# Cross-attention and a ternary feed-forward on eight cores: loads regrouped, high parts moved to ScalarE, first tiles reordered

## The chip, the cores and the metric

The kernel runs on all eight cores of one Trainium2 chip, each core on one element of the batch, with no exchange between them. Its time is in microseconds (us) on the device, of the slowest core, lower being better. Engines are called PE (TensorE, matmuls), DVE (VectorE), ACT (ScalarE), POOL (GpSimd) and SP (SyncE, which here only issues DMAs).

## The reference

For each batch element, x is 56 rows of 128 numbers and the context 1500 rows of 128.

```
xn  = layernorm(x);  xn = stable_layernorm(xn, g_in)
q   = xn @ Wq                         # 16 heads of 64, scaled by 1/8
k,v = split(context @ Wkv), one null key and value put in front
sim = q k^T  (16 x 56 x 1501);  attn = softmax(sim)
out = (attn v) @ Wo;  x = x + stable_layernorm(out, g_out)
y   = layernorm(x), rounded to int8 steps; weights rounded to -1, 0, 1
x   = x + down(silu(gate(y)) * up(y)), with its input rounded as well
```

## The kernel before, in words

Keys and values are never formed. Each head's query is multiplied by that head's key weights ("key queries", qk), so that the scores are qk times the transposed context ctxT. In the same way the probabilities are multiplied by the context itself, and the result by the value weights. The 16 heads times 56 rows are 896 rows, cut into seven tiles of 128 (t = 0 to 6). A tile's scores fill three PSUM banks of 512 columns (the third holds 476 and the null key's). Two tiles of scores fit in PSUM.

For accuracy each fp32 factor is split in a high and a low part: qk and ctxT into fp32r pairs, probabilities and context into fp16 pairs. A product is then three matmuls (L896 to L898 for scores, L963 to L965 for the context sums).

The life of a tile: PE writes the scores (score_tile); DVE reduces their negated maximum (L613) and adds a constant (L624, or L628 where the maximum is taken bank by bank); ACT exponentiates (exp, L462). Then the probabilities get their parts in the tile `halves`. Before the change ACT casts the high part of bank 0 (first_high_part, L471), DVE those of banks 1 and 2 in one instruction (high_parts, L646). Low parts are differences: POOL makes banks 0 and 2 (L387), DVE bank 1 (L655); for tile 0 POOL makes bank 2 alone and DVE 0 and 1. SP sends each bank through a transposing DMA to pT (L333), tile after tile and bank after bank, each waiting for its parts. PE multiplies pT by the parts of the context (context_sum) and spreads the inverse sums over rows (spread_sums); DVE multiplies the two (drain_attn, L680). Tile 6 is transposed on PE (turn, L911) and not by DMA. values_of(g) and project(g) apply the value and output weights by groups of heads.

Each engine executes its instructions in the written order, with semaphores between engines; the orders are written out by hand at the end of each engine's block. keep_warm(n, bank) issues n matmuls of ones by ones, 256 columns wide, into a PSUM bank whose content is not used.

At the start x comes by a DMA from ACT's queue (L495), and the pair of columns g_in and null key by a second one (L496). SP issues all other loads in the order wqk_0, ctxT_0, wqk_1, ctxT_1, wqk_2, context, wv, wo, ffn and two small ones (L337 to L346). The joint weights wqk hold the query and key weights of 2, 2 and 4 pairs of heads. DVE and POOL norm x, PE transposes it (L1007), DVE multiplies it by g_in (xnT, L711) and PE forms the queries in three pieces (queries(n), L865). ACT and DVE copy them out of PSUM, each a half (copy_queries, L444 and L581), PE forms the key queries in four pieces (key_queries, L879), and ACT or DVE casts their high part (high_queries, L450 and L587) and DVE the low part (L592). high_ctxT and low_ctxT do the same for the transposed context by banks. The context's own parts need a scale from the sum of its squares: ACT sums (L437), PE totals (square_total, L933), DVE and POOL make the scale (context_square L601, L367), POOL the high parts of the context (L373) and DVE the low parts (low_context(n), L607).

Of the kernel before, what the change touches and what calls it, by code (L numbers as in the profile page):

```python
# [14 lines left out]
P = 128  # L15
# [22 lines left out]

PROBS = 3
# [29 lines left out]
WARM, WARM_X, WARM_Q, WARM_NORM, WARM_HIDDEN = 22, 3, 3, 32, 20  # L69


def build(nc, a, out):

    with ExitStack() as stack:
# [16 lines left out]
        columns = sb("columns", [P, 2])  # L91
        gin, null_key = columns[:, 0:1], columns[:, 1:2]
        wqk = [sb(f"wqk_{n}", [P, p1 - p0, 2, P]) for n, (p0, p1) in enumerate(PIECES)]
# [85 lines left out]
        columns_loaded = sem("columns_loaded")  # L179
# [141 lines left out]
        def _(sp):  # L321
            def transposed(t, b):

                i = t % HALVES
                if b == 0:
# [14 lines left out]
            sp.dma_start(wqk[2][:], a["wqk_2"]).then_inc(wqk_loaded[2], 16)  # L340
# [16 lines left out]
        def _(pool):  # L357
# [19 lines left out]
            def low_part(t, b):  # L377
                i = t % HALVES
                pool.wait_ge(exp_done, exps(t, b))
                if b == 0:  # L380
                    pool.wait_ge(pads_cleared, 1)
# [46 lines left out]
        def _(act):  # L428
# [66 lines left out]
            act.dma_start(xin[0:N, :], a["x"]).then_inc(x_loaded, 16)  # L495
            act.dma_start(columns[:], a["columns"]).then_inc(columns_loaded, 16)  # L496
# [5 lines left out]
            high_queries(0)  # L502
            copy_queries(1)
            high_ctxT(2)
# [9 lines left out]
            first_high_part(1)  # L514
            high_queries(3)
            repeat_inverses(0)
            for t in range(2, TILES - 1):
                exp(t, 0)
                first_high_part(t)
# [29 lines left out]
        def _(dve):  # L549
# [88 lines left out]
            def high_parts(t):  # L638

# [3 lines left out]
                if t >= HALVES:  # L643
                    for b in range(1, BANKS):
# [474 lines left out]
```

## Time and profile before

| what | value |
|---|---|
| median of 3 runs | 81.06 us (80.87 to 82.32) |
| profiled execution, its own time | 80.78 us |
| its span on the slowest core, core 4 | 79.4 us |
| spans of the other cores | 77.4 to 79.0 us |
| busy on core 4: PE, DVE, ACT, POOL | 63.0, 48.9, 31.8, 28.2 us |
| DMA queue of SP | 9.24 MB, 55.1% of 16 engines' span |
| chain that ended last, shares | PE 40%, DVE 28%, issue 12%, DMA 8%, ACT 5% |

The span runs from the first to the last instruction; 1.38 us of the profiled execution's time lie outside it. The shares are averages over stages with different limits. The clock that PE was granted changes along the span between full speed (2.4 GHz) and half of it.

### The profile page before, as it was taken

The page shows a single profiled execution, that of the slowest core. Times are in us where ns is not written, and L with a number is a line of the kernel's source. Part 1 is how long each engine was busy: PE and PEld are TensorE (multiplying, and loading weights), DVE is VectorE, ACT ScalarE, POOL GpSimd, SP SyncE. Part 2 cuts the span into 40 slices and gives each one's busy share as a digit, 9 for nine tenths or more (in the row PEclk, how much of TensorE's full clock was granted, in tenths as well). Part 3 has the DMA queues.
Part 4 walks back from the last instruction along what each step waited for, and adds up shares of the span by engine and source line. Part 5 has one row for each costly group of instructions (what it writes and reads, how often), then busy time and mean ns, then how long its engine had stood idle before and what let it go on. Part 6 is the DMA issues. An engine that isn't in the chain of part 4 may idle for free.

```text
span 79.4 us, 1875 instructions; the slowest of 8 cores (77.4 to 79.4 us)
## 1 busy us (share of the span) xinstructions
PE 63.0 (79%) x550; PEld 51.8 (65%) x550; DVE 48.9 (62%) x122; ACT 31.8 (40%) x75; POOL 28.2 (36%) x40
## 2 busy tenths in 40 slices
PE   2973498999973895269999999599898999947650
PEld 2651476888942884167998989479687976825430
DVE  0051177287369899998589989864701066776840
ACT  0700035282499226615829386569220208004010
POOL 4202000000291992970947749280098100220000
PEclk9999555558999999995799999999999999999999
DMA  0598989993000695699196999999300000000000
GB/s 0 150 174 277 334 243 358 292 312 135 0 4 8 132 185 93 123 185 194 29 191 103 209 177 197 179 181 158 68 4 8 0 0 0 0 0 0 0 8 14
DMA packets 20669, 9.38 MB, mean 118 GB/s; under 512 B 19340, under 2 KB 19508, under 8 KB 20660
## 3 DMA queue, kind: packets, MB, share of 16 engines
q1 hardware_dynamic: 20446, 9.24, 55.1%
q8 instruction: 5, 0.08, 0.5%
q10 hardware_dynamic: 214, 0.03, 0.4%
q14 instruction: 4, 0.03, 0.2%
HBM read 4.52 MB, written 0.03 MB: 57 GB/s over the span
## 4 chain that ended last, share of the span: by engine, by line
PE 40%; DVE 28%; issue 12%; DMA 8%; ACT 5%; DVEq 1%; ACTq 1%
DVE part_neg L613 9%; DMA columns<-in_columns 8%; PE scores L896 5%; PE scores L897 4%; PE scores L898 4%; DVE halves L646 4%; DVE ctx_parts L607 3%; ACT probs L462 3%; PE scores L911 2%; PE scores L987 2%; PE attn L963 2%; PE scores L998 2%; PE attn L965 2%; PE attn L964 2%; PE attn L879 1%
## 5 line engine op out<-in xcount | busy, mean ns | idle before, releaser
L387 POOL TENSOR_TENSOR halves<-probs,halves 128x512 f16<-128x512 f32 x11 | 15.6, 1422 | 10.6 <-DVE halves L646 9.0
L462 ACT ACTIVATE probs<-scores,neg_max 128x1501 f32<-128x1501 f32 (+2 forms) x11 | 11.6, 1055 | 8.8 <-DVE neg_max L624 6.9
L963 PE MATMUL attn<-pT,ctx_parts 128*128 128x128 f16 x72 | 12.5, 219 | 3.0 <-DVE ctx_parts L607 3.0
L613 DVE TENSOR_REDUCE part_neg<-scores 128x1 f32<-128x1501 f32 (+2 forms) x11 | 12.6, 1149 | 1.6 <-PE scores L901 1.3
L856 PE MATMUL attn<-ones 128*128 128x256 bf16 x80 | 11.5, 305 | 1.5 <-DVE ones L697 1.5
L965 PE MATMUL attn<-pT,ctx_parts 128*128 128x128 f16 x72 | 12.5, 219 | 0.0
L964 PE MATMUL attn<-pT,ctx_parts 128*128 128x128 f16 x72 | 12.5, 219 | 0.0
L896 PE MATMUL scores<-ctxT_hi,qk_hi 128*128 128x512 f32 (+1 forms) x21 | 10.5, 502 | 1.0 <-DVE qk_lo L592 0.5
L856 PEld LDWEIGHTS attn<-ones 128*128 128x128 bf16 x80 | 8.4, 110 | 3.7 <-issue 1.9
L897 PE MATMUL scores<-ctxT_lo,qk_hi 128*128 128x512 f32 (+1 forms) x21 | 9.5, 453 | 0.0
L898 PE MATMUL scores<-ctxT_hi,qk_lo 128*128 128x512 f32 (+1 forms) x21 | 9.4, 450 | 0.0
L963 PEld LDWEIGHTS attn<-pT,ctx_parts 128*128 128x128 f16 x72 | 7.1, 99 | 3.5 <-issue 3.3
L964 PEld LDWEIGHTS attn<-pT,ctx_parts 128*128 128x128 f16 x72 | 7.0, 98 | 0.0
L965 PEld LDWEIGHTS attn<-pT,ctx_parts 128*128 128x128 f16 x72 | 7.0, 98 | 0.0
L896 PEld LDWEIGHTS scores<-ctxT_hi,qk_hi 128*128 128x128 f32 x21 | 4.8, 227 | 2.3 <-issue 1.6
L367 POOL TENSOR_TENSOR ctx_scale<-ctx_square,minus_half 128x1 f32<-128x1 f32 x1 | 0.6, 567 | 14.9 <-DVE ctx_square L601 14.9
L655 DVE TENSOR_TENSOR halves<-probs,halves 128x512 f16<-128x512 f32 x7 | 5.4, 769 | 0.6
L363 POOL TENSOR_TENSOR rstd<-var_eps,minus_half 56x1 f32<-56x1 f32 x3 | 1.7, 553 | 11.0 <-DVE var_eps L784 6.0
L898 PEld LDWEIGHTS scores<-ctxT_hi,qk_lo 128*128 128x128 f32 x21 | 4.8, 228 | 1.1
L897 PEld LDWEIGHTS scores<-ctxT_lo,qk_hi 128*128 128x128 f32 x21 | 4.8, 229 | 0.6
L487 ACT COPY spread<-side 128x128 f32<-128x128 f32 x7 | 1.9, 267 | 7.8 <-PE side L926 7.7
L646 DVE CAST halves<-probs 128x1024 f16<-128x1024 f32 x6 | 4.1, 691 | 0.5 <-issue 0.5
(146 smaller groups left out, 115.9 us busy)
## 6 DMA issues: line engine op xcount, KB each, us to landing
ctx<-in_ctx SPq DMA_DIRECT2D x1, 768.0 KB, 10.7
ffn<-in_ffn SPq DMA_DIRECT2D x1, 768.0 KB, 14.4
wqk<-in_wqk SPq DMA_DIRECT2D x2, 256.0 KB, 5.2
ctxT<-in_ctxT SPq DMA_DIRECT2D x1, 512.0 KB, 6.6
wqk<-in_wqk SPq DMA_DIRECT2D x1, 512.0 KB, 8.3
wv<-in_wv SPq DMA_DIRECT2D x1, 512.0 KB, 11.9
wo<-in_wo SPq DMA_DIRECT2D x1, 512.0 KB, 13.3
pT<-halves SPq DMA_TRANSPOSE x18, 3.3
```

The costliest lines, as they stand in the source:

```text
L387: pool.tensor_tensor(halves[:, i, b, 1, :], probs[:, t % PROBS, b * BANK:(b + 1) * BANK], halves[:, i, b, 0, :], ALU.subtract).then_inc(lo ...
L462: nc.scalar.activation(probs[:, t % PROBS, b0 * BANK:c1], score_span(t, (b0, b1)), ACT.Exp, bias=neg_max[:, t:t + 1], accum_out=part_sum[: ...
L613: dve.tensor_reduce(part_neg[:, t, n:n + 1], score_span(t, (b0, b1)), AX.X, ALU.max, negate=True).then_inc(maxima_found, 1)
L646: dve.tensor_copy(halves[:, i, 1:, 0, :], probs[:, t % PROBS, BANK:].rearrange("p (b n) -> p b n", n=BANK)).then_inc(hi_ready, 1)
L655: dve.tensor_tensor(halves[:, i, b, 1, :], probs[:, t % PROBS, b * BANK:(b + 1) * BANK], halves[:, i, b, 0, :], ALU.subtract).then_inc(vec ...
L856: nc.tensor.matmul(bank[:, 0:2 * P], warm[:, 0:P], warm, start=True, stop=True)
L896: nc.tensor.matmul(dst, qk_hi[:, rows], ctxT_hi[:, keys], start=True, stop=False)
L897: nc.tensor.matmul(dst, qk_hi[:, rows], ctxT_lo[:, keys], start=False, stop=False)
L898: last = nc.tensor.matmul(dst, qk_lo[:, rows], ctxT_hi[:, keys], start=False, stop=True)
L963: nc.tensor.matmul(dst, ctx_parts[:, 0, c, :], pT[:, b, 0, i, rows], start=(c == 0), stop=False)
L964: nc.tensor.matmul(dst, ctx_parts[:, 0, c, :], pT[:, b, 1, i, rows], start=False, stop=False)
L965: last = nc.tensor.matmul(dst, ctx_parts[:, 1, c, :], pT[:, b, 0, i, rows], start=False, stop=(c == CHUNKS - 1))
```

## The change

1. x leaves ACT's queue and is issued first on SP's. g_in and the null key no longer have a DMA: they are the first 2 of 64 columns (the rest zeros) put in front of wqk_0, and come with it in one DMA into the tile `head`. The multiply by g_in waits for that load.
2. ACT casts the high parts of banks 0 and 1 in one instruction (first_high_parts, which waits for the exponential of bank 1), DVE only that of bank 2 (last_high_part). Low parts and transposes of bank 1 wait accordingly.
3. The orders of DVE, ACT and PE are rewritten for the first four tiles: queries(1) behind the first bank of scores, eight more warm-up matmuls ahead of that bank, the total of squares ahead of the last bank of tile 1, the third copy of the queries within tile 1's maxima, low_context(0) behind tile 2's maxima, context_sum(0) in two pieces around tile 4's scores.
4. values_of(0) goes ahead of tile 6's turns on PE, and its copy on ACT behind the first exponential of tile 6.

```
+            sp.dma_start(xin[0:N, :], a["x"]).then_inc(x_loaded, 16)
             for n, cols in enumerate(LOADS):
-                sp.dma_start(wqk[n][:], a[f"wqk_{n}"]).then_inc(wqk_loaded[n], 16)
+                sp.dma_start(head[:] if n == 0 else wqk[n].rearrange("p k e n -> p (k e n)"), a[f"wqk_{n}"]).then_inc(wqk_loaded[n], 16)
...
-            def first_high_part(t):
+            def first_high_parts(t):
                 i = t % HALVES
-                act.wait_ge(exp_done, exps(t, 0))
+                act.wait_ge(exp_done, exps(t, 1))
                 if t >= HALVES:
-                    act.wait_ge(pT_landed[i][0], 16 * landings(t - HALVES))
-                nc.scalar.copy(halves[:, i, 0, 0, :], probs[:, t % PROBS, 0:BANK]).then_inc(first_hi_ready, 1)
+                    for b in range(BANKS - 1):
+                        act.wait_ge(pT_landed[i][b], 16 * landings(t - HALVES))
+                nc.scalar.copy(halves[:, i, 0:BANKS - 1, 0, :],
+                               probs[:, t % PROBS, 0:(BANKS - 1) * BANK].rearrange("p (b n) -> p b n", n=BANK)
+                               ).then_inc(first_hi_ready, 1)
...
-            act.dma_start(xin[0:N, :], a["x"]).then_inc(x_loaded, 16)
-            act.dma_start(columns[:], a["columns"]).then_inc(columns_loaded, 16)
...
             high_queries(0)
+            high_ctxT(2)
             copy_queries(1)
-            high_ctxT(2)
             high_queries(1)
             sum_squares(0)
             sum_squares(1)
             exp(0, 0)
-            first_high_part(0)
             copy_queries(2)
             exp(0, 1)
+            first_high_parts(0)
             exp(0, 2)
             exp(1, 0)
...
-            for b in range(BANKS):
-                exp(TILES - 1, b)
+            exp(TILES - 1, 0)
+            copy_values(0)
+            exp(TILES - 1, 1)
+            exp(TILES - 1, 2)
             repeat_inverses(5)
+            turned_high(TILES - 1, 0)
             copy_spread(4)
-            for b in range(BANKS):
-                turned_high(TILES - 1, b)
-            copy_values(0)
+            turned_high(TILES - 1, 1)
+            turned_high(TILES - 1, 2)
...
-                dve.tensor_copy(halves[:, i, 1:, 0, :],
-                                probs[:, t % PROBS, BANK:].rearrange("p (b n) -> p b n", n=BANK)).then_inc(hi_ready, 1)
+                dve.tensor_copy(halves[:, i, BANKS - 1, 0, :], probs[:, t % PROBS, (BANKS - 1) * BANK:]
+                                ).then_inc(hi_ready, 1)
...
             low_queries(0)
+            low_ctxT(1)
             copy_queries(1)
-            low_ctxT(1)
             low_ctxT(2)
             low_queries(1)
             maxima(0)
+            context_square()
             maximum(1, 0)
-            context_square()
             maximum(1, 1)
             low_maximum(1)
+            copy_queries(2)
             maximum(1, 2)
             row_maximum(1)
             low_part(0, 0)
-            copy_queries(2)
-            high_parts(0)
-            low_part(0, 1)
             high_queries(2)
             low_queries(2)
-            low_context(0)
+            low_part(0, 1)
+            last_high_part(0)
             sum_rows(0)
             invert_sums(0)
             maxima(2)
+            low_context(0)
             low_context(1)
-            high_parts(1)
+            low_queries(3)
+            last_high_part(1)
             low_part(1, 1)
             invert_sums(1)
             low_context(2)
-            low_queries(3)
             invert_scale()
             maxima(3)
-            drain_attn(0)
             for t in range(2, TILES - 1):
-                high_parts(t)
+                last_high_part(t)
                 low_part(t, 1)
                 invert_sums(t)
+                drain_attn(t - 2)
...
             key_queries(0)
+            keep_warm(WARM_K, scores[:, 2])
+            score_tile(0, (0,))
             queries(1)
-            score_tile(0, (0,))
+            score_tile(0, (1,))
             key_queries(1)
-            score_tile(0, (1, 2))
-            score_tile(1)
+            score_tile(0, (2,))
+            score_tile(1, (0, 1))
             square_total()
+            score_tile(1, (2,))
             queries(2)
-            score_tile(2, (0, 1))
             key_queries(2)
             key_queries(3)
-            score_tile(2, (2,))
+            score_tile(2)
             score_tile(3)
-            context_sum(0)
+            context_sum(0, (0, 1))
             spread_sums(0)
             score_tile(4)
+            context_sum(0, (2,))
             spread_sums(1)
...
+            values_of(0)
             for b in range(BANKS):
                 turn(TILES - 1, b)
             spread_sums(4)
             context_sum(4)
-            values_of(0)
```

## Rows read from the trace of the kernel before

**Rows 1.** Page: granted TensorE clock, tenths of full speed in 40 equal slices.
```profile
PEclk9999555558999999995799999999999999999999
```

**Rows 2.** Chain of waits of core 4: start us, length us, what.
```profile
1.74 6.53 DMA columns<-in_columns
...
10.07 0.64 PE attn L856 x3
10.71 1.15 PE attn L879 x4
...
12.93 0.76 PE scores L896
...
25.96 0.66 issue
...
55.55 0.34 PE scores L982 x4
55.88 0.42 PE scores L987 x8
```

**Rows 3.** Timeline of core 4, first 13 us: start, length, engine, line, what, idle before.
```profile
1.53 0.42 SPq L339 DMA_DIRECT2D ctxT<-in_ctxT  x1
...
4.28 0.28 DVE L699 BATCH_NORM_STATS2 stats<-xin 56x6 f32<-56x128 f32 x1 [2.96 <-DMA xin<-in_x]
...
6.95 0.24 PE L1007 MATMUL side<-identity,xw 56*128 56x56 f32 x1 [1.39 <-DVE xw L707]
...
8.44 0.28 DVE L711 TENSOR_SCALAR xnT<-side,columns 128x56 f32<-128x56 f32 x1 [1.63 <-DMA columns<-in_columns]
```

**Rows 4.** Lines L338 (first two wqk loads) and L339 (ctxT loads): issue to landing.
```profile
DMA to landing us min/median/max: 3.5/5.2/6.9
...
DMA to landing us min/median/max: 6.6/6.8/7.0
```

**Rows 5.** Timeline of core 2, first 10 us.
```profile
3.31 0.29 DVE L699 BATCH_NORM_STATS2 stats<-xin 56x6 f32<-56x128 f32 x1 [1.98 <-DMA xin<-in_x]
...
6.26 0.35 PE L1007 MATMUL side<-identity,xw 56*128 56x56 f32 x1
```

**Rows 6.** Windows of core 4: length, busy PE, PEld, DVE, ACT, POOL; clock; DMA share, GB/s.
```profile
36.00:38.00 2.00, 2.00 (x6) 1.61 (x5) 1.70 (x5) 1.29 (x1) 0.37 (x1) 0.50 0.96 179
...
42.00:52.00 10.00, 9.02 (x100) 7.99 (x98) 9.16 (x18) 6.70 (x17) 6.60 (x7) 1.00 0.94 179
```

**Rows 7.** Timeline of core 4, DVE, 19 to 36.5 us.
```profile
19.02 0.21 DVE L628 TENSOR_SCALAR neg_max<-part_neg,low_neg 128x1 f32<-128x1 f32 x1 [0.18 <-DVE part_neg L613]
...
21.05 0.16 DVE L601 TENSOR_SCALAR ctx_square<-attn 128x1 f32<-128x1 f32 x1 [1.20 <-PE attn L933]
...
24.68 0.40 DVE L581 TENSOR_SCALAR q<-side 64x224 f32<-64x224 f32 x1
...
25.10 0.69 DVE L646 CAST halves<-probs 128x1024 f16<-128x1024 f32 x1
...
27.20 0.97 DVE L607 SCALAR_TENSOR_TENSOR ctx_parts<-ctx,ctx_scale,ctx_parts 128x512 f16<-128x512 f32 x1
...
30.26 0.15 DVE L624 TENSOR_SCALAR neg_max<-part_neg 128x1 f32<-128x1 f32 x1
...
36.29 0.15 DVE L624 TENSOR_SCALAR neg_max<-part_neg 128x1 f32<-128x1 f32 x1
```

**Rows 8.** Groups by form: line engine op, form, count | busy, mean ns | idle before.
```profile
L471 ACT CAST halves<-probs 128x512 f16<-128x512 f32 x6 | 3.7, 620 | 0.7
L437 ACT ACTIVATE squares<-ctxT 128x1024 f32<-128x1024 f32 x1 | 1.1, 1063 | 0.0
```

**Rows 9.** Timeline of core 4, PE, from 41 us on.
```profile
41.20 0.47 PE L896 MATMUL scores<-ctxT_hi,qk_hi 128*128 128x512 f32 x1
...
51.38 0.63 PE L911 MATMUL scores<-identity,probs 128*128 128x128 f32 x4 [0.98 <-ACT probs L462]
...
56.88 0.47 PE L982 MATMUL scores<-null_row,null_value 1*64 1x168 f32 x4 [0.30 <-ACT values L493]
```

More of the change, by code:

```diff
@@ L37 @@
 PIECE_OF_KEY = (0, 1, 2, 2)
+COLUMNS = 64
 PROBS = 3
@@ L90, in build @@
         gout = sb("gout", [P, D])
-        columns = sb("columns", [P, 2])
-        gin, null_key = columns[:, 0:1], columns[:, 1:2]
-        wqk = [sb(f"wqk_{n}", [P, p1 - p0, 2, P]) for n, (p0, p1) in enumerate(PIECES)]
+        head = sb("head", [P, COLUMNS + PIECES[0][1] * 2 * P])
+        gin, null_key = head[:, 0:1], head[:, 1:2]
+        wqk = [head[:, COLUMNS:].rearrange("p (k e n) -> p k e n", e=2, n=P)]
+        wqk += [sb(f"wqk_{n}", [P, p1 - p0, 2, P])[:] for n, (p0, p1) in enumerate(PIECES) if n > 0]
         wv = sb("wv", [P, H, DH])
@@ L324, in transposed @@
                 i = t % HALVES
-                if b == 0:
+                if b < BANKS - 1:
                     sp.wait_ge(first_hi_ready, t + 1)
@@ L636, in maxima, with last_high_part @@
                 row_maximum(t)
-            def high_parts(t):
+            def last_high_part(t):
                 i = t % HALVES
@@ L643, in high_parts @@
                 if t >= HALVES:
-                    for b in range(1, BANKS):
-                        dve.wait_ge(pT_landed[i][b], 16 * landings(t - HALVES))
-                dve.tensor_copy(halves[:, i, 1:, 0, :],
-                                probs[:, t % PROBS, BANK:].rearrange("p (b n) -> p b n", n=BANK)).then_inc(hi_ready, 1)
+                    dve.wait_ge(pT_landed[i][BANKS - 1], 16 * landings(t - HALVES))
+                dve.tensor_copy(halves[:, i, BANKS - 1, 0, :], probs[:, t % PROBS, (BANKS - 1) * BANK:]
+                                ).then_inc(hi_ready, 1)
             def low_part(t, b):
                 i = t % HALVES
-                if b == 0:
+                if b < BANKS - 1:
                     dve.wait_ge(first_hi_ready, t + 1)
@@ L708, in _ @@
                               ).then_inc(xw_ready, 1)
-            dve.wait_ge(columns_loaded, 16)
+            dve.wait_ge(wqk_loaded[0], 16)
             dve.wait_ge(xT_filled, 1)
@@ L941, in weight_total, with context_sum @@
                 nc.tensor.matmul(weights_col, ones[:], wabs[:], start=True, stop=True).then_inc(weights_total, 1)
-            def context_sum(t):
+            def context_sum(t, banks=range(BANKS)):
                 dst = attn_bank[t][:, 0:P]
@@ L953, in context_sum @@
                     pe.wait_ge(exp_done, exps(5, 0))
-                for b in range(BANKS):
+                for b in banks:
                     if t == 0:
@@ L966, in context_sum @@
                                                 stop=(c == CHUNKS - 1))
-                last.then_inc(attn_ready, 1)
+                if banks[-1] == BANKS - 1:
+                    last.then_inc(attn_ready, 1)
             def values_of(g):
@@ L1091 @@
     shared = {
-        "columns": np.stack([np.asarray(L0_xattn_g_in), np.tile(null_kv[0], 2)], axis=1),
-        **{f"wqk_{n}": wqk[:, p0:p1] for n, (p0, p1) in enumerate(PIECES)},
+        **{f"wqk_{n}": wqk[:, p0:p1].reshape(P, -1) for n, (p0, p1) in enumerate(PIECES)},
         "wv": Wkv[:, H * DH:].reshape(D, H, DH),
@@ L1102 @@
     }
+    columns = np.zeros((P, COLUMNS), f32)
+    columns[:, 0], columns[:, 1] = np.asarray(L0_xattn_g_in), np.tile(null_kv[0], 2)
+    shared["wqk_0"] = np.concatenate([columns, shared["wqk_0"]], axis=1)
     in_maps = []
```

13 lines of the change are left out of this document (5 added, 8 removed).

## The prediction

> **What bounds the kernel now.** I read the page first. Its row of granted TensorE clock is the one to look at: nines until 8 us, fives until about 18, nines again, and a dip near 36 [rows 1]. So PE runs at 1.2 GHz twice. Next the chain of waits, in order of time. It opens with one transfer: the columns (g_in), issued on ScalarE's queue at 1.74 us, took 6.53 us [rows 2]. Third, the timeline of the first 13 us: x let the statistics start at 4.28, its transpose ran at 6.95, and the multiply by g_in started at 8.44 after 1.63 us of waiting for the columns [rows 3]. Fourth, VectorE's timeline from 19 to 36 us. Here DVE is nearly always busy, and one number after another (the negated maximum of tile 0 at 19.02, of tile 2 at 30.26, of tile 3 at 36.29) sets when ScalarE may exponentiate [rows 7]. Last, PE from 41.20 on: in 42 to 52 us it is busy 9.02 of 10, and the missing 0.98 is exactly the idle time ahead of the turns at 51.38 [rows 6, 9]. From tile 4's scores on PE is therefore the bound and DVE follows it; before, DVE is, and before 19 us a slow PE and late data are.
>
> The sum is made on core 4, against the profiled execution: span 79.4, 1.38 us around it, 80.78 together. The median of the three runs, 81.06, is 0.28 above; I add that at the end.
>
> **1. Start.** Two DMAs leave ScalarE's queue and one is added to SP's, ahead of all. On core 4 x took from the start of the span to 4.28; on core 2 its statistics began at 3.31 and the transpose at 6.26, by then held up by the 22 warm-up matmuls and not by x [rows 3, 5]. With x at the head of the queue I take core 2's numbers: transpose at 6.26, 0.35 long, multiply at 6.6, if g_in is there. g_in now arrives with the first weights. Of the two wqk loads before, the faster took 3.5 us from issue [rows 4]; issued one slot later (about 1.5) and one eighth larger, it lands near 5.3: no wait. So 8.44 becomes 6.6: **-1.8**. Ends: x as late as on core 4 gives multiply at 7.2 to 7.3 (-1.2); a faster x gains nothing, the warm-ups hold. Cost of the move: SP's first issue slot (0.42 busy, about 0.47 apart) [rows 3]. Every later load is issued 0.47 later, and the head brings 32 KB more. The first ctxT load, issued at 1.53, took 6.6 (the columns' landing at 8.27 fits it) [rows 2 to 4], thus landed at 8.1, and now at about 8.7. DVE wants it at about 8.4, so this costs 0 to 0.3; the q copies cover the rest, and PE's own work covers the later loads.
>
> The Trainium skill ("DMA: Bandwidth & Descriptors", section "Issuing engines are not separate DMA queues") says that DMAs from different engines end up on the same 16 DMA engines and interleave, and that issuing on several engines at once saves only issue time. By that rule x gains nothing from its new place, and the sum would have -1.2 here. The trace is with the rule for the columns: issued on the other queue 0.2 us after the ctxT load, they took 6.53 us where it took 6.6 [rows 2, 4]. For x it leaves it open, as 3.31 and 4.28 on two cores show [rows 3, 5].
>
> **2. First tile, to the maximum of tile 0** (10.58 us from 8.44 to 19.02) [rows 3, 7]. Order: queries(1) now follows the first bank of scores, and eight warm-ups stand before it. They are 8/3 of the three warm-ups that took 0.64 at 1.2 GHz [rows 2], so 1.7 us there, 0.85 at 2.4. The hole they fill (end of the key queries, about 11.86, to the first scores at 12.93 [rows 2]) is 1.07. If PE keeps 2.4 GHz they are free, the scores of tile 0 take half the time, and the stage is then limited by DVE (two low parts of ctxT, three reductions): first scores at about 10.3, the second key queries at 12.8, their parts at 13.8, and some 2.5 for the reductions and their combination, 16.3. That is 9.7 after 6.6, so -0.9. If the clock is lost, the warm-ups stand 0.6 us in the way, against 0.1 saved elsewhere: +0.5. All of PE's gaps after 5.6 us shrink, but on the slowest of eight cores I expect the loss still. I take **+0.5**, ends -0.9 and +0.9.
>
> **3. Maximum of tile 0 to that of tile 2** (19.02 to 30.26, 11.24 us) [rows 7]. Removed from DVE's path: the idle 1.20 ahead of the context's scale, since its total now stands before tile 1's last bank on PE and is taken before tile 1's maxima; the copy of the queries, 0.40, which moves into a time when DVE waits for PE anyway; low_context(0), 0.97, moved behind tile 2's maxima [rows 7]; and the 0.66 in which DVE waited for the late key queries [rows 2]. That is 3.23. Added: low_part(0, 0) now waits for ScalarE's cast of two banks after exp(0, 1). A cast of one is 0.62 and an activation of 1024 columns 1.06 [rows 8], so DVE waits 0 to 1.06; I take 0.5, half, since exp(0, 1) ends about as DVE arrives. And in tile 1's maxima DVE now waits for queries(2), queued on PE behind tile 1's scores, with the last reduction behind that wait: 0.5, between 0 and 1.0. The high parts took 0.69 for 1024 columns, and low_part waited for them [rows 7]; a cast of 512 is half of that by my estimate, and DVE's low_part doesn't wait for it: -0.4. In this stage the wait for ScalarE stands in its place, so I leave it out. **-2.2**; ends -3.2 and -0.7.
>
> **4. Tile 2 to tile 3** (30.26 to 36.29) [rows 7]. low_context(0) has come in, +0.97; high_parts has shrunk, -0.4. **+0.6**.
>
> **5. Tile 3's maximum to the turns** (36.29 to 51.38) [rows 7, 9]. Scores of tile 5 start at 41.20, 4.91 after that maximum, because PE crossed 36 to 38 us at a clock of 0.50 [rows 6] and because context_sum(0), waiting for the last low context, stood ahead of tile 4's scores. Now only two of its banks do. The earliest possible is the exponential behind it, about 2.2 after the maximum. A loss of the clock for a time like that before (the five and seven of rows 1, some 3.4 us at half speed, 1.7 lost) makes it 3.9: -1.0, with 0.1 for the high parts; more of the 0.4 that DVE saves per tile doesn't show, since PE has no gap there. Without the loss it is -2.7, of which some 0.6 goes again, as DVE then bounds the last two tiles: -2.1. I take **-1.1**. ScalarE's longer cast (+0.43 a tile) lies in its idle time: it waits for each maximum.
>
> **6. Tail.** values_of(0), from 55.55 to 56.30 [rows 2], moves into the idle 0.98 ahead of the turns [rows 9]: 0.75 comes off PE. values_of(1) no longer waits for its copy: from 56.30 to 56.88 [rows 2, 9], 0.58. ScalarE's copy, within that 0.58 and so some 0.3 long, now stands between exp(6, 0) and exp(6, 1) and delays the later turns: +0.3. **-1.0**, ends -0.4 and -1.3. After that, drains and norm are as before.
>
> Sum: -1.8 + 0.5 - 2.2 + 0.6 - 1.1 - 1.0 = -5.0. 80.78 - 5.0 = 75.8, and with 0.28, **76.1 us**.
>
> **The rivals.**
> A: the clock stays up on every core. Steps 2 and 5 then give -0.9 and -2.1: 73.7. For it: shorter gaps from 6 to 13 us. Against it: the record lost it on this core at 8 us and again at 36, with DVE as the bound in between, and that it still is. Chance 0.18.
> B: DVE trades its work for waits. It waits the full 1.06 for ScalarE's cast and 1.0 for queries(2) and gets little else back, so step 3 is -0.7 where it was -2.2 (+1.5), and the tail gives half (+0.5): 78.1. For it: the new waits are for engines that are busy themselves. Against it: their work on tile 0 moves forward together with DVE's. Chance 0.20.
> C: the queue rule holds and the early gain is given back: x comes as before (-1.2 in step 1), ctxT and all later loads are 0.5 late and DVE waits for them, step 3 is -0.7 and step 5 is 0, because PE still runs slowly through tile 4's scores. -1.2 + 0.9 - 0.7 + 0.6 + 0 - 0.4 = -0.8: 80.3. Chance 0.15.
> D: slower. PE's clock falls near 8 us and does not rise for long, although PE is busy. Before, it stayed down from 8 to 18 us with PE hardly pausing [rows 1, 2], so work alone doesn't bring it back at once. From about 11 us to tile 4's scores PE has four tiles (some 2.2 each at full clock, as from 41.20), and some 5.6 for queries, key queries (1.15 for four at half clock [rows 2]), totals and two banks of context_sum(0): 14.4. At half clock that is 28.8, and tile 4 begins at 40. From there to tile 5's scores is one tile of scores and one of context, 4.6 (two such took 41.20 to 50.40 [rows 9]), and 0.6 for the rest of context_sum(0): 45.2 in place of 41.20, and the time is 81.06 + 4.0 - 1.0 = 84.1. It decides (over 82.7) once the clock stays down until about 37 us; before it was 18 [rows 1]. Chance 0.07.
> Forecast 0.40.
>
> **How the numbers follow.** The likeliest case with its bounds is 74.8 to 77.6. The whole range is 73.2 to 80.0: it holds nearly all of A, all of B and the lower third of C. Left out are D, 0.07, two thirds of C, 0.10, and 0.03 of A. Two per cent, that is 79.4 and 82.7, is about what a measurement can tell from no change. Faster: 0.18 + 0.40 + 0.20 = 0.78. Same is C, 0.15, and slower D, 0.07.
>
> **What would show it.** Step 1: the multiply by g_in at about 6.6 us, waiting for PE and for no DMA. Step 2: three warm-ups in 0.33 us and not 0.64, and the maximum of tile 0 at 16 to 17.9. Step 3: no idle time ahead of the context's scale, and 9.0 us to the maximum of tile 2; under B, DVE's low parts wait for ScalarE's cast. Step 5: scores of tile 5 four us or less after tile 3's maximum. Step 6: no gap between values_of(0) and the turns over 0.3 us. The prediction fails if DVE's new waits exceed 2 us, or if the clock is lost for longer than before.

## The result, and the profile after

The changed kernel takes **76.5 us** (median of 4 runs, 76.12 to 76.73) against 81.09 of the kernel before in the same series (80.87 to 82.32). The ratio is 0.943, with a 95% interval from 0.938 to 0.948. 76.1 was predicted. That the total came out so close is luck: two errors of opposite sign nearly cancelled, so the stages are worth more than the sum. In some executions some cores show a lower granted clock and the time is longer by up to some per cent; such executions are in the medians and ranges, and ratios and their intervals leave them out.

The profiled execution took 76.45 us; its slowest core is core 2, with a span of 74.9. The table sets it against core 4 of before. "Max of tile n" is the start of the instruction that completes the negated maximum.

| stage | before (core 4) | after (core 2) | difference | predicted |
|---|---|---|---|---|
| start to multiply by g_in | 8.44 | 6.64 | -1.80 | -1.8 |
| to max of tile 0 | 10.58 | 9.62 | -0.96 | +0.5 |
| to max of tile 2 | 11.24 | 9.67 | -1.57 | -2.2 |
| to max of tile 3 | 6.03 | 6.24 | +0.21 | +0.6 |
| to the turns | 15.09 | 15.23 | +0.14 | -1.1 |
| to the result | 25.50 | 24.64 | -0.86 | -1.0 |
| to the end of the span | 2.52 | 2.86 | +0.34 | 0 |

First the granted clock, from the page:

```profile
PEclk9999999999857999995699999999999999999999
```

Against [rows 1], the fives from 8 to 18 us are gone. Two short dips are left, near 20 to 23 and 34 to 37 us (this page is core 1's, with a span of 74.8; core 2 has the first alone). By windows of one microsecond no core of the changed kernel loses the clock before 18 us, and seven lose it between 18 and 23; of the kernel before, all eight lost it between 8 and 12.

The start is read from the timeline of core 2 (start, length, engine, line, what, idle before):

```profile
1.07 0.45 SPq L339 DMA_DIRECT2D xin<-in_x  x1
...
1.99 0.41 SPq L342 DMA_DIRECT2D ctxT<-in_ctxT  x1
...
2.86 0.28 DVE L703 BATCH_NORM_STATS2 stats<-xin 56x6 f32<-56x128 f32 x1 [1.52 <-DMA xin<-in_x]
...
6.26 0.27 PE L1011 MATMUL side<-identity,xw 56*128 56x56 f32 x1
...
6.64 0.27 DVE L715 TENSOR_SCALAR xnT<-side,head 128x56 f32<-128x56 f32 x1 [1.26 <-PE side L1011]
...
8.68 0.43 DVE L575 CAST ctxT_hi<-ctxT 128x512 fp32r<-128x512 f32 x1 [0.47 <-DMA ctxT<-in_ctxT]
```

The multiply by g_in waits for PE's transpose and no longer for the columns [rows 3]. The first ctxT load, issued at 1.99 where it was at 1.53, lands at 8.6, and DVE waits 0.47 us for it: the delay that the extra DMA at the head of the queue passes on. On four cores it lands in time and DVE does not wait.

DVE of core 2 from 12 to 36 us, which answers to [rows 7]:

```profile
13.94 1.28 DVE L619 TENSOR_REDUCE part_neg<-scores 128x1 f32<-128x512 f32 x2
...
16.26 0.21 DVE L634 TENSOR_SCALAR neg_max<-part_neg,low_neg 128x1 f32<-128x1 f32 x1 [0.17 <-DVE part_neg L619]
16.39 0.15 DVE L607 TENSOR_SCALAR ctx_square<-attn 128x1 f32<-128x1 f32 x1
...
20.28 0.69 DVE L659 TENSOR_TENSOR halves<-probs,halves 128x512 f16<-128x512 f32 x1 [0.33 <-ACT halves L475]
...
24.10 1.72 DVE L619 TENSOR_REDUCE part_neg<-scores 128x1 f32<-128x1501 f32 x1 [1.30 <-PE scores L904]
25.93 0.15 DVE L630 TENSOR_SCALAR neg_max<-part_neg 128x1 f32<-128x1 f32 x1
...
32.17 0.15 DVE L630 TENSOR_SCALAR neg_max<-part_neg 128x1 f32<-128x1 f32 x1
...
33.36 0.33 DVE L684 SCALAR_TENSOR_TENSOR attnT<-attn,inv_ctx,spread 128x128 f32<-128x128 f32 x1
33.60 1.71 DVE L619 TENSOR_REDUCE part_neg<-scores 128x1 f32<-128x1501 f32 x1
35.42 0.15 DVE L630 TENSOR_SCALAR neg_max<-part_neg 128x1 f32<-128x1 f32 x1
```

The idle 1.20 ahead of the context's scale is gone, and the new wait for ScalarE's cast is 0.33 us. But the maxima of tile 2 now wait 1.30 us for PE's scores, which were formed while the clock was low (mean 0.59 from 20 to 24 us). The feared wait of DVE for queries(2) did not come; it is PE that waits for DVE's copy of them:

```profile
19.12 0.45 PE L882 MATMUL attn<-q,wqk 128*128 128x112 f32 x2 [1.19 <-DVE q L587]
```

The clock of core 2 falls behind this wait. Core 5 has the same wait (1.17) and keeps its clock, so the wait alone does not decide it.

PE of the same core from 32 us to the turns has three idle times ahead of an instruction:

```profile
33.94 0.22 PE L966 MATMUL attn<-pT,ctx_parts 128*128 128x128 f16 x1 [2.11 <-DVE attnT L684]
...
41.10 0.22 PE L966 MATMUL attn<-pT,ctx_parts 128*128 128x128 f16 x1 [1.16 <-DMA pT<-halves]
...
47.40 0.63 PE L914 MATMUL scores<-identity,probs 128*128 128x128 f32 x4 [0.26 <-ACT probs L464]
```

The last answers to the 0.98 of [rows 9]. The first is a wait for drain_attn(0): context_sum(1) writes the PSUM bank that context_sum(0) wrote, so it needs DVE to have read it, and that drain stands in the new order behind the work on tile 2's parts. The second is a wait for a transposed tile. The chain of waits has it as one long piece:

```profile
34.82 6.15 DMA pT<-halves
```

It issued at 34.82 and landed at 40.97. The median of the 18 transposing DMAs is 3.4 us.

What did each of the two cost? All eight cores wait 2.1 to 2.3 us for the drain. On cores 0, 2, 3 and 4, which keep the clock, the scores of tile 5 start 3.75 us after tile 3's maximum, where it was 4.91 before, and on cores 0, 3 and 4, where no transposed tile is late enough to hold PE, the stage to the turns takes 13.9 to 14.2 us: 0.9 to 1.2 less than before. A wait as long stood ahead of context_sum(0) in the kernel before, for DVE's last low context:

```profile
34.34 0.22 PE L963 MATMUL attn<-pT,ctx_parts 128*128 128x128 f16 x1 [2.13 <-DVE ctx_parts L607]
```

So by its length the wait for the drain takes nothing from these cores that they had before. What the slow cores lost is something else: the clock on four of them, 1.16 us for a transposed tile on core 2.

On cores 1, 5, 6 and 7 the clock falls behind the wait. Core 1, PE's timeline and then windows (length, busy PE, PEld, DVE, ACT, POOL; clock; DMA share, GB/s):

```profile
33.64 0.27 PE L966 MATMUL attn<-pT,ctx_parts 128*128 128x128 f16 x1 [2.10 <-DVE attnT L684]
```

```profile
32.00:34.00 2.00, 0.36 (x4) 0.39 (x5) 1.98 (x6) 1.60 (x2) 1.39 (x1) 0.87 0.93 177
34.00:36.00 2.00, 2.00 (x22) 2.00 (x20) 1.80 (x3) 1.92 (x5) 0.90 (x3) 0.50 0.89 169
```

PE did 0.36 us of work in 32 to 34 us, then came back at half the clock. Core 2 did less in the same stretch and kept it:

```profile
32.00:34.00 2.00, 0.06 (x2) 0.09 (x3) 1.87 (x7) 1.42 (x2) 1.09 (x1) 1.00 1.01 187
```

On those four cores tile 4's maximum to tile 5's takes 6.3 to 6.4 us, on the other four 4.9. Core 2 keeps the clock and pays at the next tile, 5.75 us where the others need 4.4 to 4.7. Either way about 1.4 us are gone, and the spans meet: 74.8 for core 1, 74.9 for core 2. The three cores that paid neither have spans of 72.8 to 73.3.

### The profile page after: what moved, and what is told of

Its sections match the earlier page's. It is cut to its first block, busy times and chain, and to the rows that moved or that the text cites. A ratio compares the mean times of both kernels' runs of the same rounds, so it can differ in the third digit from the quotient of the medians.

```text
span 74.8 us, 1887 instructions; the slowest of 8 cores (72.8 to 74.9 us)
## 1 busy us (share of the span) xinstructions
PE 62.2 (83%) x558; PEld 51.1 (68%) x558; DVE 47.5 (63%) x122; ACT 34.1 (46%) x75; POOL 26.3 (35%) x40
## 4 chain that ended last, share of the span: by engine, by line
PE 52%; DVE 27%; issue 12%; ACT 4%; DVEq 1%; ACTq 0%
DVE part_neg L619 10%; PE attn L859 7%; PE scores L899 5%; PE attn L966 4%; PE attn L968 4%; PE attn L967 4%; PE scores L900 4%; PE scores L901 4%; PE scores L1002 2%; DVE ctx_parts L613 2%; PE scores L991 2%; PE scores L914 2%; PE side L882 2%; PE attn L882 2%; PE scores L868 1%
## 5 line engine op out<-in xcount | busy, mean ns | idle before, releaser
L389 POOL TENSOR_TENSOR halves<-probs,halves 128x512 f16<-128x512 f32 x11 | 14.2, 1288 | 12.9 <-DVE halves L650 10.6
L966 PE MATMUL attn<-pT,ctx_parts 128*128 128x128 f16 x72 | 13.9, 232 | 2.9 <-DVE attnT L684 2.1
L967 PE MATMUL attn<-pT,ctx_parts 128*128 128x128 f16 x72 | 13.9, 232 | 0.0
L968 PE MATMUL attn<-pT,ctx_parts 128*128 128x128 f16 x72 | 13.8, 232 | 0.0
L966 PEld LDWEIGHTS attn<-pT,ctx_parts 128*128 128x128 f16 x72 | 7.6, 106 | 3.4 <-issue 3.2
L899 PE MATMUL scores<-ctxT_hi,qk_hi 128*128 128x512 f32 (+1 forms) x21 | 9.6, 459 | 0.3 <-DVE qk_lo L598 0.2
L900 PE MATMUL scores<-ctxT_lo,qk_hi 128*128 128x512 f32 (+1 forms) x21 | 8.8, 421 | 0.0
L901 PE MATMUL scores<-ctxT_hi,qk_lo 128*128 128x512 f32 (+1 forms) x21 | 8.7, 413 | 0.0
L967 PEld LDWEIGHTS attn<-pT,ctx_parts 128*128 128x128 f16 x72 | 7.5, 105 | 0.0
L968 PEld LDWEIGHTS attn<-pT,ctx_parts 128*128 128x128 f16 x72 | 7.5, 105 | 0.0
L475 ACT CAST halves<-probs 128x1024 f16<-128x1024 f32 x6 | 6.3, 1046 | 0.8 <-ACT probs L464 0.6
L899 PEld LDWEIGHTS scores<-ctxT_hi,qk_hi 128*128 128x128 f32 x21 | 4.2, 202 | 1.4 <-issue 0.6
L659 DVE TENSOR_TENSOR halves<-probs,halves 128x512 f16<-128x512 f32 x7 | 4.8, 684 | 0.3 <-ACT halves L475 0.3
```

What stands on the lines that cost most here:

```text
L389: pool.tensor_tensor(halves[:, i, b, 1, :], probs[:, t % PROBS, b * BANK:(b + 1) * BANK], halves[:, i, b, 0, :], ALU.subtract).then_inc(lo ...
L475: nc.scalar.copy(halves[:, i, 0:BANKS - 1, 0, :], probs[:, t % PROBS, 0:(BANKS - 1) * BANK].rearrange("p (b n) -> p b n", n=BANK)).then_in ...
L659: dve.tensor_tensor(halves[:, i, b, 1, :], probs[:, t % PROBS, b * BANK:(b + 1) * BANK], halves[:, i, b, 0, :], ALU.subtract).then_inc(vec ...
L899: nc.tensor.matmul(dst, qk_hi[:, rows], ctxT_hi[:, keys], start=True, stop=False)
L900: nc.tensor.matmul(dst, qk_hi[:, rows], ctxT_lo[:, keys], start=False, stop=False)
L901: last = nc.tensor.matmul(dst, qk_lo[:, rows], ctxT_hi[:, keys], start=False, stop=True)
```

## The experiments

They were run in three series, in which the kernel before took 80.94, 80.82 and 80.4 us. So ratios compare better than medians here; where the two tell a gain differently, both are given.

**The loads alone.** The kernel before with part 1 only.

```
 # before, and:
+            sp.dma_start(xin[0:N, :], a["x"])          # first on SP
-            act.dma_start(xin[0:N, :], a["x"])
-            act.dma_start(columns[:], a["columns"])    # now in head, with wqk_0
```

> The kernel before with part 1 alone (x first on SP's queue, g_in with the first weights). Theory 1 (the 4.6 us are the sum of separate stages: start 1.8, clock of the first tile 1.0, tiles 0 to 2 1.6, tail 1.2, with 0.7 to 0.9 lost between): multiply by g_in near 6.6 us, its lead of 1.8 on the slowest core is carried to the end, the clock is still lost near 8 to 11 us: 79.3 us, ratio 0.978. Theory 2 (the early start is what keeps PE's clock up, and the rest follows): clock kept, 77.5 us or less. Theory 3 (lead is given back, since the ctxT loads are late): 80.5 or more.

Measured: 77.87 us (77.86 to 79.91), ratio 0.961 (0.953 to 0.968). Part 1 brings 3.2 us where its stage brings 1.8. Most of the rest is the clock. The multiply by g_in comes at 5.84 to 6.72 us, and seven of eight cores then keep full speed through tile 0: from there to the maximum of tile 0 is 8.1 to 8.9 us on these, 9.1 on core 1, which lost the clock from 10 to 13, and 10.58 on core 4 of the kernel before, 9.6 to 9.7 on its seven others. So it is part 1 that saves the clock at the first tile, with the old orders as well. Core 1 is the slowest of this kernel. The run also shows that the new first tile is slower than the old: 9.62 us in the changed kernel, at full clock.

**x from ScalarE's queue.** The changed kernel with x issued there again, and the columns still in `head`.

```
-            sp.dma_start(xin[0:N, :], a["x"])
+            act.dma_start(xin[0:N, :], a["x"])
```

> The changed kernel with x issued from ScalarE's queue again, everything else as changed (g_in with the first weights, which are now SP's first DMA). Theory 1 (x gained by being first on the queue): statistics start at 3.3 to 4.5 us as before, spread over the cores, multiply by g_in at 6.6 to 7.5. Theory 2 (the queue rule: DMAs of all queues share the same engines, x's place on SP's queue gives nothing): statistics at 2.9 to 3.3 as in the changed kernel, the ctxT loads 0.4 us earlier.

Measured, one execution: 75.86 us. Core 4's timeline:

```profile
1.07 0.64 ACTq L500 DMA_DIRECT2D xin<-in_x  x1
...
4.04 0.28 DVE L703 BATCH_NORM_STATS2 stats<-xin 56x6 f32<-56x128 f32 x1 [2.71 <-DMA xin<-in_x]
...
7.14 0.28 DVE L715 TENSOR_SCALAR xnT<-side,head 128x56 f32<-128x56 f32 x1 [0.58 <-PE side L1011]
```

The statistics start at 3.32 to 4.05 us over the eight cores, against 2.86 to 3.25 with x on SP's queue; the multiply at 6.62 to 7.14 against 5.89 to 6.71. x at the head of SP's queue is worth up to 0.8 us at the statistics and 0.4 at the multiply, since on several cores the warm-ups hold PE until 6.26 anyway. It is paid for by the first ctxT load, which lands at 7.6 to 8.6 us with x ahead of it and at 6.7 to 7.5 without. The total, of one execution, does not show a gain. Most of the first stage is thus g_in, which no longer comes last.

Both DMAs of x are issued at 1.07 us, so the queue saved x no issue time. The Trainium skill ("DMA: Bandwidth & Descriptors", section "Issuing engines are not separate DMA queues") says that DMAs of all issuing engines interleave on the same 16 DMA engines. The measurement fits that: on ScalarE's queue x travels beside the load of `head`, issued in the same moment on SP's; at the head of SP's it has 0.5 us alone. The prediction had used the rule to say that x's place gains nothing, which is more than the rule says: what counts is what is issued ahead of it and beside it.

**No warm-ups ahead of the first bank.**

```
-            keep_warm(WARM_K, scores[:, 2])
```

> The changed kernel without the eight warm-ups ahead of the first scores. Theory 1 (they keep PE's clock up through the first tile): clock lost between 8 and 18 us on most cores, maximum of tile 0 about 1 us later than 16.3, 77.5 us, ratio 0.956. Theory 2 (the earlier start keeps it up by itself): maximum of tile 0 at 16.3, 76.5 us, or 76.0 if they stand in the way.

Measured: 77.37 us (76.56 to 83.05, too wide for a ratio). The profiled execution took 76.56, no more than the changed kernel. Its page shows the slowest core, core 4:

```profile
PEclk9999955569999999999999999999999999999998
```

Cores 1, 4 and 6 lost the clock between 9 and 16 us, with the maximum of tile 0 at 17.5 to 17.9 us; on the five others it stands at 15.3 to 15.9, as with the warm-ups (15.6 to 16.3). So the eight matmuls cost nothing where the clock stays, and without them three of the eight cores of this execution lose it. The total does not show it, because no core of this execution loses the clock near 34 us, though each waits 2.1 to 2.3 us for drain_attn(0): the three slow cores have spans of 74.8 to 74.9, as the slowest of the changed kernel.

**The old order of the first tile.** queries(1) ahead of the first bank of scores again, with the copies and parts on ScalarE and DVE in their old places, four warm-ups and not eight; all else as changed.

```
             key_queries(0)
+            queries(1)
             keep_warm(WARM_K, scores[:, 2])            # WARM_K 8 -> 4
             score_tile(0, (0,))
-            queries(1)
-            score_tile(0, (1,))
             key_queries(1)
-            score_tile(0, (2,))
+            score_tile(0, (1, 2))
```

> The changed kernel with the order of the first tile as before on PE, VectorE and ScalarE (queries(1) ahead of the first scores, its copies ahead of low_ctxT(1)), and four warm-ups behind queries(1) in place of eight. Theory 1 (with an early start the new order of the first tile costs 1.3 us, since the second key queries start at 12.4 and not at 10.8 us): maximum of tile 0 at 14.5 to 15.0 where the changed kernel has 15.6 to 16.3, of tile 3 near 30.5; if that lead survives, 75.2 us, ratio 0.928. Theory 2 (later waits are what set the end, above all transposes that take 5 to 6 us near 35 us): same lead at tile 3's maximum, but turns as before, 76.2 us. Theory 3 (the new order is needed to keep the clock): clock lost near 10 us on several cores, 77 us.

Measured: **75.14 us** (74.83 to 75.42), ratio 0.932 (0.925 to 0.938). The clock stays up before 18 us on all cores. The multiply by g_in to the maximum of tile 0 takes 8.1 to 8.7 us against 9.3 to 9.7, and the lead lasts: turns at 44.1 to 45.8 us, 45.3 to 47.4 with the change, results at 68.9 to 70.5, 70.1 to 72.1. The new order of the first tile costs 1.3 us in its stage; the total is 1.4 us lower by the medians, 0.9 by the ratios. The four warm-ups fewer should have no part in it, since by the run before they cost nothing where the clock stays. The new order delays the second key queries, and with them the reductions: the first starts at 12.20 us on core 2 of the loads-only kernel, at 13.94 above.

**drain_attn(0) early again.** The wait that the profile named, made shorter.

```
             maxima(3)
+            drain_attn(0)
             for t in range(2, TILES - 1):
...
-                drain_attn(t - 2)
                 if t > 2:
+                    drain_attn(t - 2)
                     sum_weights(t - 3)
```

> The changed kernel with VectorE's drain_attn(0) put back ahead of the loop, before last_high_part(2). Theory 1 (PE's 2.1 us of idle time ahead of context_sum(1) ends with this drain, which stands behind a high part, a low part and an inverse; that is what the forecast's step 5 missed): idle time about 1.0, scores of tile 5 about 1 us earlier, 75.6 us, ratio 0.933. Theory 2 (PE only waits elsewhere, for tile 5's exponential or a transposed bank): 76.3 to 76.5.

Measured: 76.53 us (76.02 to 79.58), ratio 0.943 (0.937 to 0.949): nothing. PE's timeline of its slowest core, core 1, tells where it went:

```profile
32.86 0.22 PE L967 MATMUL attn<-pT,ctx_parts 128*128 128x128 f16 x1 [1.17 <-DVE attnT L684]
...
38.10 0.22 PE L967 MATMUL attn<-pT,ctx_parts 128*128 128x128 f16 x1 [0.58 <-DVE attnT L684]
...
41.09 0.22 PE L967 MATMUL attn<-pT,ctx_parts 128*128 128x128 f16 x1 [1.49 <-DMA pT<-halves]
```

The wait shrank from 2.10 to 1.17 us and no core loses the clock near 33 any more; tile 4's maximum to tile 5's is 4.8 us on all eight, 0.1 less than on the steady cores of the changed kernel. So the shorter wait itself brings next to nothing; what it may save is the clock. But then every core does what only core 2 did: tile 5's maximum to tile 6's is 5.0 to 5.9 us, with PE waiting for transposed parts. On the slowest core one loss took the place of the other, 15.4 us from tile 3's maximum to the turns and not 15.2 to 15.5. And no core keeps the 13.9 to 14.2 us that three had there: all need 14.5 to 15.4.

**Why the transposes are slow there.** The view of the DMA queues of the changed kernel's core 2, from 32 to 34 us and from 36 to 38 (packets, MB, share of 16 engines):

```profile
q1 hardware_dynamic: 1495, 0.37, 100.9%
...
q1 hardware_dynamic: 561, 0.14, 127.8%
q8 instruction: 1, 0.02, 3.7%
```

In the second stretch a third as many packets get through, though the engines are busy for longer, and beside them is one packet of another queue that carries instructions. Before the change the same packet stands at 41 us on core 4. I took it for PE's next instructions, fetched after a fixed number of them, and moved that number: the same warm-up columns in more, or in fewer, matmuls.

```
-            keep_warm(WARM, attn)                      # 22 of 256 columns
+            for _ in range(2 * WARM):                  # 44 of 128
+                nc.tensor.matmul(attn[:, 0:P], warm[:, 0:P], warm[:, 0:P], start=True, stop=True)
```

> The changed kernel with its 22 first warm-up matmuls of 256 columns replaced by 44 of 128: the same columns, but 22 more pairs of weight load and matmul, 44 instructions more, ahead of all of PE's work. Theory (the slow transposes come with a packet of the queue q8, and that packet is PE's next instructions, fetched after a fixed number of them): q8's packet and the slow transposes come about 1.2 us earlier in the program, since PE issues some 72 instructions in 2 us there, so 2.3 to 2.8 us behind tile 3's negated maximum and not 3.3 to 4.1. Rival (the packet is tied to another engine, to the data or to the time): it stays at 3.3 to 4.1 us behind that maximum. The time is 76.0 to 77.0 us under both.

The other kernel has 11 of 512 columns:

```
+            for _ in range(WARM // 2):
+                nc.tensor.matmul(attn[:, 0:4 * P], warm[:, 0:P], ones4[:].bitcast(BF16), start=True, stop=True)
```

> The changed kernel with its 22 first warm-up matmuls of 256 columns replaced by 11 of 512: 22 instructions fewer ahead of all of PE's work, and one memset more on DVE at the start. Theory (instruction fetch of PE): q8's packet comes 0.6 us later in the program, 4.1 to 4.7 us behind tile 3's negated maximum. Rival (another engine, data or time): 3.3 to 4.1 us. The time is 76.0 to 77.0 us under both.

Measured: 76.12 and 77.08 us. In steps of 0.2 us the packet comes 4.0 us behind tile 3's maximum with 44 more instructions (core 3), 4.05 with 22 fewer (core 3), and 3.8 and 4.0 in the changed kernel (cores 2 and 4). It did not move: for this packet my theory of PE's count falls. It is not tied closely to tile 4's maximum either: over the eight cores of all fourteen kernels it starts between 0.65 us ahead of it and 1.5 behind. Which engine's instructions it holds stays open.

The next packet of that queue did move, and it answers the other half of the question. In the changed kernel it comes at 48.2 to 50.3 us on the eight cores, with 44 more instructions at 42.6 to 44.6. The view of the DMA queues from 40 to 44 us and from 46 to 50, first core 4 of the changed kernel, then core 2 of the one with more instructions (of pT, the number issued in that stretch and the median time to landing):

```profile
pT<-halves SPq DMA_TRANSPOSE x4, 3.3
...
q8 instruction: 1, 0.02, 1.4%
pT<-halves SPq DMA_TRANSPOSE x2, 4.4
```

```profile
q8 instruction: 1, 0.02, 1.6%
pT<-halves SPq DMA_TRANSPOSE x4, 3.9
...
pT<-halves SPq DMA_TRANSPOSE x3, 3.2
```

On all eight cores the first two transposes of tile 4 take 4.1 to 5.1 us where they took 3.2 to 3.5, and the last two of tile 5 take 3.1 to 3.4 where they took 3.9 to 5.6. On core 3 of the kernel without the eight warm-ups the packet comes early too, at 45.5 us, and the slow transposes are the three issued from 42.6 to 45.4. Over all fourteen kernels, 469 of the 2016 transposes were in flight when a packet of this queue began; their median is 4.8 us and all but 11 took more than 3.5. The median of the others is 3.3; 158 of them took 3.9 or more. So the slow transposes go with the packet and not with the place in the program. How the packet delays them stays open.

**The tail undone.** values_of(0) behind the turns again, its copy behind all casts.

```
-            values_of(0)
             for b in range(BANKS):
                 turn(TILES - 1, b)
             spread_sums(4)
             context_sum(4)
+            values_of(0)
```

> The changed kernel with part 4 undone (values_of(0) behind context_sum(4), its copy and the spread copy where they were). Theory 1 (the tail's gain is additive, since PE is the bound from the turns on): from the first turn to the result 25.6 us where the changed kernel has 24.7; 77.4 us, ratio 0.954. Theory 2 (the 0.3 us that the copy costs the turns cancels most of it): 76.7.

Measured: 77.19 us (77.11 to 77.6), ratio 0.958 (0.951 to 0.964). From the first turn to the result it is 25.5 to 25.7 us over the eight cores, against 24.6 to 24.8, and the 0.98 ahead of the turns is back. Part 4 is worth 0.9 us there; in the total it is 0.7 by the medians and 1.2 by the ratios.

**Loads and tail together**, on the kernel before.

> The kernel before with parts 1 and 4 alone: x first and g_in with the first weights, and values_of(0) ahead of the turns with its copy behind the first exponential of tile 6. Theory (the parts add up: 3.2 us from the loads, 1.0 from the tail, and the high parts and the new orders of the first tiles bring little, since the new first tile costs 1.3): 76.9 us, ratio 0.949, and 24.7 us from the first turn to the result. Rival (the tail's gain needs the new orders ahead of it, since PE has no gap at the turns without them): 77.9 us and 25.6 us from the turn to the result.

Measured: 77.04 us (76.92 to 78.98), ratio 0.955 (0.950 to 0.960), 24.6 to 25.1 us from turns to result. The tail's gain does not need the new orders. Parts 2 and 3 together bring what is left to 76.5: 0.5 us by the medians, 1.0 by the ratios.

**The high parts undone.** DVE casts banks 1 and 2, ScalarE bank 0, with the waits for them; for tile 0 DVE's cast stands ahead of its low part again. All else as changed. The same kernel was run in two series. In the first it took 78.3 us, with runs from 77.05 to 80.33 and no ratio.

```
-                nc.scalar.copy(halves[:, i, 0:BANKS - 1, 0, :], ...)
+                nc.scalar.copy(halves[:, i, 0, 0, :], probs[:, t % PROBS, 0:BANK])
-                dve.tensor_copy(halves[:, i, BANKS - 1, 0, :], ...)
+                dve.tensor_copy(halves[:, i, 1:, 0, :], ...)
```

> The changed kernel with part 2 undone: ScalarE casts the high part of bank 0 alone, VectorE those of banks 1 and 2 in one instruction, everything else (orders too) as changed. Theory 1 (from tile 3 on PE is the bound, so VectorE's saving of 0.3 to 0.4 a tile shows only in tiles 0 to 3): 0.5 to 0.8 us slower, 77.1, ratio 0.951. Theory 2 (it is the main gain, six tiles of 0.4): 78.6 or more. Theory 3 (ScalarE's longer cast costs as much as it saves): 76.5.

> The changed kernel with part 2 undone: DVE casts the high parts of banks 1 and 2 in one instruction, ScalarE that of bank 0 alone. Theory (the cast moved to ScalarE frees 0.4 us of DVE a tile, but from tile 3 on the transposes and PE bound the time): the maxima of tiles 3 and 4 are 0.3 to 0.7 us later, the turn by at most 0.5, and the time is 76.6 to 77.0, ratio 0.945 to 0.950. Rival (DVE bounds all the way to the turns): 0.4 us a tile over five tiles, 2.0 us later at the turn, 78.5 us, ratio 0.968.

Measured, the second time: 78.6 us (78.5 to 78.74), ratio 0.974 (0.967 to 0.981). I had expected 76.6 to 77.0 in the second series and 77.1 in the first; that falls, and the rival's 78.5 is met, but not by its mechanism of 0.4 us a tile. Where the same stretch of the clock is lost (core 4 of both kernels, 18 to 22 us), tile 2's maximum to the turns is 21.06 us against 20.14, so 0.9 later and not 2.0. The slowest cores tell the rest. PE's timeline of core 0, and its windows:

```profile
34.60 0.27 PE L964 MATMUL attn<-pT,ctx_parts 128*128 128x128 f16 x1 [2.73 <-DVE attnT L682]
```

```profile
34.00:36.00 2.00, 1.40 (x14) 1.43 (x15) 1.97 (x4) 1.59 (x6) 1.85 (x3) 0.50 0.56 108
36.00:38.00 2.00, 2.00 (x22) 2.00 (x20) 1.61 (x4) 1.51 (x2) 1.20 (x2) 0.50 1.86 129
38.00:40.00 2.00, 2.00 (x10) 1.71 (x9) 0.94 (x2) 1.01 (x4) 1.99 (x3) 0.50 0.55 120
```

PE waited 2.73 us for the same drain, now later by DVE's longer casts. Cores 0, 5 and 6 then stay at 1.2 GHz from 34 to 40 us, twice as long as in the changed kernel, and need 7.6 us from tile 4's maximum to tile 5's where the steady ones need 4.8. Cores 1 and 4 waited 2.73 us too: core 1 lost the clock from 36 to 39 us and core 4 kept it. So the long losses come behind the longest waits, but not behind each; that the one makes the other is an inference. The fastest run of the first series took 77.05 us, near what was expected; no core's mean clock is below 0.939 in it, where the cores with the long loss have 0.918 or 0.919.

With part 3 but without part 2 the kernel is slower than with parts 1 and 4 alone on the old orders: ratio 0.974 against 0.955. So in these runs the new orders pay only together with the shared casts, and neither of the two parts has a price by itself.

**A better version.** The old first tile and the early drain together, with the copy of values_of(0) behind the third exponential of tile 6.

> early_back with drain_attn(0) ahead of the loop and the copy of values_of(0) behind tile 6's exponentials. Theory 1 (leads add up): 1.3 from the first tile, 0.5 from the drain, 0.25 from the copy: 74.5 us, ratio 0.919. Theory 2 (slow transposes near 35 us set when the scores of tile 6 start, so that only the copy counts): 75.9 to 76.2.

Measured: **74.6 us** (74.02 to 77.81), ratio 0.922 (0.914 to 0.930). The page of its slowest core, core 5:

```profile
PEclk9999999999569999999999999999999999999999
```

It is the only core with a dip; the seven others never leave full speed between 8 and 50 us. Results come at 68.4 to 69.7 us. PE still waits for transposed parts on every core, and the time from tile 3's maximum to the turns, 14.4 to 14.8 us, lies between the 13.9 and the 15.5 of the old first tile alone. Its interval overlaps that of the old first tile alone, so the half microsecond between them is likely but not shown.

## Why the prediction was right or wrong

- **Step 1 held.** Transpose at 6.26 and multiply at 6.64, as worked out, and the columns' wait is gone. Of its parts, the weight lay on g_in more than on x.
- **Step 2 missed by 1.5 us.** I chose a lost clock and +0.5, though I had written the other end, -0.9, and -0.96 came. The trace hinted at it: PE's gaps after 5.6 us were waits for late data. What that end hid is a loss: the 9.7 us that I worked out for it were met (9.62), but with the clock held the old order needs 8.1 to 8.3 on most cores, so the new one costs 1.3 us.
- **Step 3 was mis-sized:** -2.2 predicted, -1.57 measured. The removals came as listed. The feared waits were 0.33 us and none, not 0.5 and 0.5. The term that was missing is a loss of PE's clock from 20 to 23 us on seven cores, for which DVE waits 1.30 us at the scores of tile 2. On core 5, which kept the clock there, the stage is 8.33 us, so -2.9.
- **Step 4:** +0.21 where +0.6 was predicted. Core 5, with no wait before, has 6.80 us, +0.8: some of what step 3 lost in waiting is won back here.
- **Step 5 was wrong in its mechanism:** -1.1 predicted, +0.14 measured on the slowest core. Its first half came out by luck. I had the scores of tile 5 start 3.9 us after tile 3's maximum, because of a lost clock; on four cores they start 3.75 after it, at full clock, because PE waits 2.1 us for drain_attn(0). I never asked what context_sum(1) waits for: the move of that drain into the loop is in the diff, and the shared PSUM bank in the code, and I costed that edit at nothing. On cores 0, 3 and 4 nothing more follows and the stage is 0.9 to 1.2 us shorter, the predicted size. On the others the clock is lost behind that wait or, on core 2, a slow transpose holds PE for 1.16 us; for the landing of the transposes the sum had no term.
- **Step 6 was near:** -1.0 predicted, -0.86 in the table and 0.9 by the run with it undone. One term was read too high. Of the 0.58 us from 56.30 to 56.88 only 0.30 is idle time [rows 9]; the rest is PE's own weight_total, which is still there after the change. With 0.30 the sum of the step is -0.75.
- Of the **rivals**, A had the clock at the first tile right and its gain of 2.1 us in step 5 wrong, and B, C and D did not happen; B's -0.7 for step 3 is further from the -1.57 than the forecast is. The sum of that step with both waits at their full size is -1.2, so its written end of -0.7 had 0.5 us of its own. Steps 2 and 5 missed by -1.5 and +1.2, the others by +0.7 together.

## What to carry to other kernels

An instruction moved in one engine's order is a promise to everything that reuses its buffer: look up who waits for its semaphore, at the first use above all, before costing the move at nothing. Where PE's clock can fall, price the old order as well as the new at both levels: here an earlier input alone kept the clock and brought 3.2 us for 1.8, and the new order was then slower than the old. Compare stages core by core, too. The wait that the profile named stood on all eight cores and cost three of them nothing, and when it was shortened the slowest core lost as much in the next stage, to another limit.

## What the runs showed of the hardware

- Transposing DMAs from SBUF to SBUF land after 3.3 to 3.4 us in the median. Those in flight when a packet of the instruction queue q8 begins take 4.8 us in the median and up to 6.2; in one such stretch 561 packets start in 2 us where 1495 did before. When the packet came 6 us earlier, the slow transposes did too.
- x and g_in some 1.5 to 2 us earlier took the loss of the clock off the first tile: eight of eight cores lost it between 8 and 12 us before, one of eight with the loads alone, none in the changed kernel. Without the eight warm-ups three of eight lost it.
- A wait of PE of 2.1 to 2.3 us near 33 us was followed by a loss of the clock on four of eight cores in the changed kernel and on none in the one without the eight warm-ups. Behind waits of 1.2 to 1.3 us at that place no core lost it.
- Cores that run the same program differ by up to 2.1 us in span (72.8 to 74.9), here by which of them lose the clock near 34 us or wait for a slow transpose.
